# A shorter range-by-range tail in the last lap of the body, and h two groups ahead

**Profiler page.** The page is one execution under the profiler, slowest core; times in us unless marked ns, Lnnn a source line. Parts: engine busy times, 40 slices in busy tenths (PEclk is TensorE's granted clock), DMA queues, the critical chain, the costliest instruction groups (busy, mean ns, idle before and its releaser), DMA issues.

```text
span 182.4 us, 2401 instructions; the slowest of 8 cores (181.6 to 182.4 us)
## 1 busy us (share of the span) xinstructions
PE 167.7 (92%) x894; PEld 141.1 (77%) x894; DVE 142.8 (78%) x158; ACT 111.6 (61%) x126; POOL 1.1 (1%) x8
## 2 busy tenths in 40 slices
PE   5388999999999999999989999979999999999980
PEld 1277979797788888898868886868788888887970
DVE  0168697978597989788779886786997997789983
ACT  3047392838484767477375936392986766779813
POOL 2000000000000000000000000000000000000000
PEclk9996999999999999999999999999999999999996
DMA  5999999999999999999999999999999999999503
GB/s 180 285 297 346 325 349 331 345 340 341 341 345 340 340 367 328 320 314 323 355 349 335 346 345 317 342 341 328 321 341 343 336 299 330 318 361 341 157 0 84
DMA packets 12739, 56.75 MB, mean 311 GB/s; under 512 B 1350, under 2 KB 2856, under 8 KB 8888
## 3 DMA queue, kind: packets, MB, share of 16 engines
q1 hardware_dynamic: 12312, 56.27, 92.6%
q10 hardware_dynamic: 416, 0.33, 0.7%
HBM read 55.96 MB, written 0.64 MB: 310 GB/s over the span
## 4 chain that ended last, share of the span: by engine, by line
DMA 47%; PE 43%; DVE 4%; ACT 3%; issue 1%; ACTq 0%; SPq 0%; DVEq 0%
DMA raw<-adj_t 43%; PE acc L444 37%; PE ps_h L423 4%; DMA items<-item_t 3%; ACT adj_hi L521 3%; DVE adj_lo L606 2%; PE acc L456 1%; DVE h_sum L590 1%; PE ps_y L465 0%; ACT o L548 0%; DVE y L615 0%; PE ps_y L476 0%; DVE o L663 0%; ACTq L551 0%; ACT h_hi L510 0%
## 5 line engine op out<-in xcount | busy, mean ns | idle before, releaser
L521 ACT CAST adj_hi<-raw 128x1250 fp32r<-128x1250 f32 (+4 forms) x87 | 97.1, 1141 | 46.1 <-DMA raw<-adj_t 45.9
L606 DVE TENSOR_TENSOR adj_lo<-raw,adj_hi 128x1250 fp32r<-128x1250 f32 (+4 forms) x87 | 113.4, 1336 | 15.2 <-ACT adj_hi L521 15.1
L444 PE MATMUL acc<-adj_hi,h_lo 128*128 128x496 f32 (+3 forms) x237 | 62.0, 365 | 4.1 <-ACT adj_hi L521 4.0
L444 PE MATMUL acc<-adj_lo,h_hi 128*128 128x496 f32 (+3 forms) x237 | 60.9, 360 | 0.3
L444 PE MATMUL acc<-adj_hi,h_hi 128*128 128x496 f32 (+3 forms) x237 | 59.8, 355 | 0.0
L444 PEld LDWEIGHTS acc<-adj_hi,h_lo 128*128 128x128 f32 (+1 forms) x237 | 40.0, 192 | 11.6 <-issue 5.1
L444 PEld LDWEIGHTS acc<-adj_lo,h_hi 128*128 128x128 f32 (+1 forms) x237 | 40.0, 191 | 8.9 <-DVE adj_lo L606 3.4
L444 PEld LDWEIGHTS acc<-adj_hi,h_hi 128*128 128x128 f32 (+1 forms) x237 | 40.2, 191 | 6.0
L590 DVE TENSOR_TENSOR h_sum<-ps_h,item_side 128x512 f32<-128x512 f32 (+2 forms) x21 | 13.8, 657 | 16.0 <-PE ps_h L423 15.9
L423 PE MATMUL ps_h<-item_side,items 128*128 128x128 f32 (+1 forms) x158 | 22.2, 289 | 4.0 <-DMA items<-item_t 4.0
L423 PEld LDWEIGHTS ps_h<-item_side,items 128*128 128x128 f32 (+1 forms) x158 | 20.3, 201 | 6.1 <-issue 5.5
(11 more groups left out here) (30 smaller groups left out, 12.2 us busy)
## 6 DMA issues: line engine op xcount, KB each, us to landing
raw<-adj_t SPq DMA_DIRECT2D x25, 1024.0 KB, 25.7
raw<-adj_t SPq DMA_DIRECT2D x5, 1125.0 KB, 28.6
items<-item_t SPq DMA_DIRECT2D x8, 512.0 KB, 25.5
raw<-adj_t SPq DMA_DIRECT2D x8, 498.0 KB, 19.3
raw<-adj_t SPq DMA_DIRECT2D x8, 496.0 KB, 18.6
raw<-adj_t SPq DMA_DIRECT2D x6, 625.0 KB, 27.6
raw<-adj_t SPq DMA_DIRECT2D x8, 256.0 KB, 14.1
raw<-adj_t SPq DMA_DIRECT2D x2, 784.0 KB, 28.5
```

The lines of the kernel that those rows point to most:

```text
L444: last = nc.tensor.matmul(acc[s][:, 0:rows], weights[0:unit.parts, h_slot, unit.b0 + b, :], moving[0:unit.parts, at:at + rows], start=not ...
L521: nc.scalar.copy(split_of(adj_hi, u), raw_of(UNITS[u])).then_inc(hi_ready, 1)
L606: nc.vector.tensor_tensor(split_of(adj_lo, u), raw_of(UNITS[u]), split_of(adj_hi, u).bitcast(FP32), ALU.subtract).then_inc(lo_ready, 1)
```

**Starting point.**

| | us |
|---|---|
| time, median of 3 runs (lowest to highest) | 185.61 (185.29 to 186.32) |
| profiled execution, its own time | 184.45 |
| its span, slowest core (all cores) | 182.4 (181.6 to 182.4) |
| TensorE busy | 167.7 (92%) |
| VectorE busy | 142.8 (78%) |
| ScalarE busy | 111.6 (61%) |
| DMA read | 55.96 MB |
| mean granted TensorE clock by core | 0.973 to 0.995 |

**Reference program.**

```python
# x, item: (10000, 128); adj: (10000, 10000), all float32
h = item @ W_item.T + b_item
b = x @ W_user.T + b_user
z = x + relu(adj @ h + b)
out = (z - mean(z)) / sqrt(var(z) + 1e-5)      # over the 128 features
```

**Patch.**

`TAIL_GROUPS` goes from 4 to 2, so 8 blocks are summed range by range (4 units in each range instead of 8) and 70 instead of 62 full blocks go through the body. The tail no longer begins a lap: it follows the last seven body blocks in the last lap. There every unit is its own transfer; the lap before it is cut in pieces of 2,048 words like the others. h is made two groups ahead, its products come behind the second unit of a group, VectorE's addition behind the group's last unit, and the splitting of that h behind the second unit of the next group.

```diff
 GROUPS = ([(FULL, 1, REST), (0, LEAD, P)]
           + [(k, GROUP_BLOCKS, P) for k in range(LEAD, FULL, GROUP_BLOCKS)])
-TAIL_GROUPS = 4
+TAIL_GROUPS = 2
 BODY = len(GROUPS) - TAIL_GROUPS
...
 TAIL_UNIT = 2
-LAST_BODY_LAP_CUTS = [1.8, 1.8, 1.8, 1.8, 1.8, 1, 1, 1, 1, 1, 1]
...
             if lap == 0 and at + ROWS > LAP - ROWS:
                 lap, at = 1, 0
             place(g, b, BODY_UNIT, 0, ROWS)
-    lap, at = lap + 1, 0
     for first, rows in RANGES:
         for g in range(BODY, len(GROUPS)):
             for b in range(0, GROUPS[g][1], TAIL_UNIT):
...
 UNITS = lay_out_units()
 LAPS = UNITS[-1].lap + 1
-TAIL_LAP = LAPS - 1
 def cut(at, end, sizes):
...
         end = max(u.at + u.words for u in UNITS[1:] if u.lap == lap)
         if lap == 0:
             cuts = cut(0, end, [1280, 1280, PIECE])
-        elif lap == TAIL_LAP - 1:
-            cuts = cut(0, end, [round(units * ROWS) for units in LAST_BODY_LAP_CUTS])
-        elif lap < TAIL_LAP:
+        elif lap < LAPS - 1:
             cuts = cut(0, end, [PIECE])
         else:
-            cuts, at = [], 0
-            for _, rows in RANGES:
-                n = rows * TAIL_GROUPS * GROUP_BLOCKS
-                cuts += cut(at, at + n, [TAIL_UNIT * rows])
-                at += n
+            cuts = [(u.at, u.words) for u in UNITS if u.lap == lap]
         for at, words in cuts:
             add(lap, at, words, P)
     return chunks, dram
...
 H_FIRST = 2
-H_IN = [[2], [3], [4, 5], [6, 7]] + [[c + TAIL_GROUPS] for c in range(4, BODY)]
+H_IN = [[c + H_FIRST] for c in range(BODY)]
+H_UNIT = [min(1, GROUPS[c][1] - 1) for c in range(BODY)]
 assert [g for gs in H_IN for g in gs] == list(range(H_FIRST, len(GROUPS)))
...
             for g in range(H_FIRST):
                 h_of(g)
             for c in range(BODY):
-                for g in H_IN[c]:
-                    h_of(g)
-                for u in GROUP_UNITS[c]:
+                for n, u in enumerate(GROUP_UNITS[c]):
                     sum_unit(u)
+                    if n == H_UNIT[c]:
+                        for g in H_IN[c]:
+                            h_of(g)
                 if c == X_GROUP:
                     x_term()
             for u in TAIL_UNITS:
...
             for c in range(BODY):
                 for n, u in enumerate(GROUP_UNITS[c]):
                     split(u)
-                    if n == 0:
-                        for g in H_IN[c][:-1]:
+                    if n == H_UNIT[c] and c > 0:
+                        for g in H_IN[c - 1]:
                             h_split(g)
-                h_split(H_IN[c][-1])
             for u in TAIL_UNITS:
                 split(u)
+                if u == TAIL_UNITS[0]:
+                    for g in H_IN[BODY - 1]:
+                        h_split(g)
                 if u == LAST_UNIT[0] + NORM_END:
                     spread_first()
             deviation(1)
...
             for c in range(BODY):
                 for n, u in enumerate(GROUP_UNITS[c]):
                     rest(u)
-                    if n == 0:
-                        for g in H_IN[c][:-1]:
-                            h_add(g)
+                    if n == H_UNIT[c] and c > 0:
+                        for g in H_IN[c - 1]:
                             h_rest(g)
-                        h_add(H_IN[c][-1])
-                h_rest(H_IN[c][-1])
+                for g in H_IN[c]:
+                    h_add(g)
                 if c == X_GROUP:
                     dve.wait_ge(consts_ready, 1)
...
                                             ).then_inc(w_res_ready, 1)
             for u in TAIL_UNITS:
                 rest(u)
+                if u == TAIL_UNITS[0]:
+                    for g in H_IN[BODY - 1]:
+                        h_rest(g)
                 for s in range(len(RANGES) - 1):
                     if u == min(LAST_UNIT[s] + SUM_END[s], LAST_UNIT[s + 1]):
                         residual(s)
```

**Outcome.** The edit cost 0.98% of the run time.

The changed kernel takes 187.6 us (median of 4 runs, 186.84 to 187.99) beside 185.69 us for the kernel before on the same chip: ratio 1.0098, 95% interval 1.0067 to 1.0129. It is 1% slower. Measured again later, five executions took 186.84 to 188.78 us beside 185.57 us, ratio 1.0115 (1.0070 to 1.0160); a sixth, of 190.19 us, fell in a slower state of the chip and counts in no ratio.

The account below looks back on a forecast made before the run. Two close limits were assumed: DMA loads until about 171 us, and TensorE, never idle on the chain after 126.83 us. Terms of +0.3, +0 to +0.9, +0 to +0.5 and -0.2 us were summed to +0.4: 186.0 us, range 184.2 to 187.9.

Parts of the forecast that it names:

- within 0.5%: Outcome class for the whole kernel: time within 0.5% of before, chance 0.42; faster 0.22, slower 0.36.
- no product and no byte goes: Whole kernel: the change removes no product and no byte; no size in us given.
- the closing chain stays: After the last sum: the closing chain is what remains of some 11 us after about 5.4 us of summing.
- fewer short transfers: Loads: fewer short transfers give back perhaps 0.2 us.
- 11 us between the loads and the end: End of the span: it ends some 11 us after the loads, about 5.4 us summing, the rest closing chain.
- the tail's shorter cover: Tail's end: four units of the last range instead of eight; VectorE's 0.7 us slack may go, +0 to +0.5 us.
- The prediction's way to be slower: Tail: normalising the first range in four units makes VectorE last by 1.5 us, late wait in full: 188.0 us.
- h moves 1.8 us behind the last wait: Last wait for data: two h groups move behind it, 1.8 us; data up to 1.5 us sooner; about +0.3 us.
- a late wait can return near 141 us: Last blocks before the tail, now in 2048-word pieces: a late wait for data can return, +0 to +0.9 us.
- the waits of ScalarE and VectorE for h shrink: ScalarE and VectorE: their waits for h shrink, but are off the path; no size given.
- The sum: All terms together: about +0.4 us on 185.61 us, giving 186.0 us.

**Why the prediction was right in range and wrong in kind.**

The prediction was 186.0 us with "within 0.5%" as the likeliest outcome; the kernel took 187.6 us, 1.0% slower, inside the stated range of 184.2 to 187.9 us.

**The loss has two causes, and either is enough for about 1%: the short tail, and a late wait for data with more work behind it.** On the eight cores of the changed kernel's trace the chain of the short tail ends last on four and TensorE's work behind that wait on the other four.

**The short tail.** With 8 blocks there are four units in each range of rows instead of eight, and the place where ScalarE and VectorE normalise the first range, four units behind that range's end, now is the last unit of the second range instead of its middle. The squares stand behind that unit's data in ScalarE's order; then reciprocals, products, the second residual, four remainders and the statistics follow one another, 7.8 us in all, while the last load of all lands only 2.6 us into it. So the last sum ends 5.1 us after the last landing, where it was 3.4 us before. With the tail of two groups kept and only the cutting of the loads in the lap before the last put back (a lap is one filling of `raw`), the kernel took 186.89 us beside 185.33 us (ratio 1.0091); with four tail groups (16 blocks) and the same old cuts it took 185.28 us (ratio 1.0005).

**The late wait, with h late.** The lap before the last was cut in 2,048-word pieces, so a unit of 1,250 words needed 106 words of the next piece and waited for the whole of it: its other words had landed at 118.8 us on the slowest core, and it was split at 123.95 us. TensorE was idle 1.5 to 2.4 us there and had five groups of h (the item side, made group by group on the chip) left instead of two, as h had been made later. On three cores the granted clock fell behind the idle stretch, 1.6 us more on the slowest core. With four tail groups, so that the first cause is away, the kernel still took 187.36 us beside 185.57 us (ratio 1.0100), though no core's clock fell there; with the old cuts put back as well it took the 185.28 us above, and with h's schedule of before put back instead 185.67 us beside 185.33 us (ratio 1.0018). The two costs don't add: whichever ends later sets the time, so undoing either alone left a loss of about 1%.

Step by step:

- That no product and no byte goes, and that the closing chain stays: right. The closing chain took 5.6 us in both. The last landing was at 173.1 us after 173.3 us; how much of that is the 0.2 us forecast for fewer short transfers no run shows. But the prediction put 11 us between the loads and the end of the kernel before, 5.4 us of them summing; the records of the slowest core's loads show 9.6 us and 4.0 us.
- That the tail's shorter cover costs +0 to +0.5 us: this step failed. It was sized by VectorE's slack of 0.7 us against TensorE, as if TensorE set the pace of the last units. It measured +1.6 us, because the chain starts from a landing: ScalarE's splitting, squares and roots (with the short waits 2.6 us, from 171.14 to 173.76 us) stand before VectorE's share of it. The prediction's way to be slower came near: normalising the first range, squeezed into four units, makes VectorE last by 1.5 us, 188.0 us with the late wait in full. It had the engine and the size, not the landing that starts the chain, and it stood outside the sum.
- That h moves 1.8 us behind the last wait while the item loads bring data 1.5 us sooner, and the two nearly cancel: data did come sooner, about 1.2 us on the slowest cores (6,144 words of that lap at 118.8 us; before, 6,750 words at 120.9 us, of which the 606 more words, 310 KB, take 0.9 us at 340 GB/s). But three groups went behind the wait, not two, 3 x 0.89 = 2.7 us, since the products also moved behind a group's second unit.
- That a late wait can return near 141 us, +0 to +0.9 us: a wait returned, but at 123 us, and with the late h behind it the loss was 1.8 us (187.36 beside 185.57 us). Not the lost pieces of one block at the lap's end made it, but where the new pieces end against the units. This the diff showed, and the prediction didn't look. The unit that lacked 106 words started 0.02 us after the next piece of 1 MB had landed (123.93 us); the kernel waits for the full count of that piece's semaphore. The Trainium skill, in "DMA: Bandwidth & Descriptors", section "Why a DMA increments its semaphore by 16 and not by 1", says that only the full count means that all data landed and that a lower count doesn't tell which bytes have.
- That the waits of ScalarE and VectorE for h shrink but are off the path: right. Behind the first 20 us VectorE waited 5.1 us in all for the products of h instead of 8.9 us (over the whole span 15.9 us in both), and with h's new schedule alone in the kernel before the ratio was 1.0009.
- The sum: with the middles of its own ranges the terms add up to +0.8 us, not to the +0.4 us that it gives; the kernel lost 1.9 us.

That the time lies in the stated range is partly luck. Both costs measured about 1 us above the top of their ranges, and only because one hides the other is the loss 1.9 us; by our estimate 1.6 and 1.8 us added to the 185.6 us of the kernel before would have made 189.0 us, outside the range.

What stays open: how much of the 1.6 us is the place of the normalising and how much the smaller number of units behind it. Without the first range's normalising the kernel took 186.94 us (ratio 1.0079), but with the late wait in the way; it wasn't tried with the old cuts put back.

**What to carry to other kernels.**

When a stage at the end is shortened, follow the chain from the landing of the data that each closing step waits for, not from the engine that was busiest: a step placed "n units behind" moves onto another unit's data when the number of units changes. When transfers are cut in one size and consumed in another, list for each consumer how many words it takes of its last piece; a few words of a large piece are a wait for all of it. If undoing each part of a change alone brings nothing back, look for two bounds of equal height and undo them together.

**What the runs showed of the hardware.**

The granted clock fell behind some of the idle stretches of TensorE and not behind others. In the changed kernel, cores 1, 2 and 4 were idle 2.06, 1.84 and 2.20 us near 123 us, and on all three it fell; on core 1 it was 1.00 from 120 to 125 us and 0.66 on average from 125 to 130 us, as part of that stretch ran at the lower of the two levels, 1.2 and 2.4 GHz. On core 3, idle for 2.4 us from 124.0 us on, it stayed at 1.00 (columns: stretch, length, busy time and count of PE, PEld, DVE, ACT, POOL, granted clock, DMA share, GB/s).

```profile
120.00:125.00 5.00, 2.94 (x16) 2.32 (x15) 1.94 (x2) 2.03 (x3) 0.00 (x0) 1.00 0.98 349
125.00:130.00 5.00, 4.98 (x23) 4.26 (x22) 5.00 (x6) 4.11 (x4) 0.00 (x0) 0.66 1.00 351
```

```profile
120.00:125.00 5.00, 4.02 (x22) 3.23 (x20) 2.96 (x3) 1.22 (x1) 0.00 (x0) 1.00 1.00 333
125.00:130.00 5.00, 3.53 (x21) 2.99 (x22) 3.67 (x4) 4.78 (x5) 0.00 (x0) 1.00 1.00 357
```

On core 4 the first nine products behind the idle stretch took 3.36 us instead of 1.72 us, so 1.6 us more on top of 2.2 us of idleness. It isn't a matter of length alone: core 3, with the longest stretch, kept 1.00, and so did core 6 with 1.85 us. The Trainium skill, in "TensorE: Matmul & The Clock Gate", section "What's actually happening", says that the throttled state is the default and that activity releases it; cores 1, 2 and 4 agree, and core 3 shows that the length of a single idle stretch doesn't decide it.

Two chips differ more than the change does: the kernel before took 188.54 us on one and 185.33 and 185.57 us on another, and the kernels traced on the first had their last landing near 176 us instead of 173 us, at mean granted clocks of 0.97 to 1.00 on both. So only ratios of kernels measured beside each other on one chip say what a change is worth.
